# Order tables of a two-layer transformer kernel laid out anew, with self-score pairs beside cross-score pairs

### What is the reference?

```python
# layer 0: attention to a bank of 256 rows, three experts mixed by a router, a gate
nx = layer_norm(x, gamma, beta)
weights = softmax((nx @ Wq) @ (ctx @ Wk).T * C ** -0.5)
evidence = weights @ (ctx @ Wv)
combined = concat([nx, evidence, anchor])
probs = softmax(combined @ router_W + router_b)
h = silu(combined @ e_w1[e] + e_b1[e])
routed = sum over e of probs[e] * (h @ e_w2[e] + e_b2[e])
x = x + sigmoid(silu(combined @ gate_w1) @ gate_w2) * (routed @ out_w + out_b)
# layer 1: 16 heads of 16 channels
x = x + g1 * self_attention(modulated_norm(x))     # rolled windows of 128 tokens
x = x + g2 * cross_attention(modulated_norm(x), ctx)   # only the 16 largest scores of 256 per row
x = x + g3 * (silu(a) * b @ w_m2 + b_m2)           # a, b = halves of modulated_norm(x) @ w_m1
```

### Which lines change?

All five order tables are laid out anew, and the lags of several items with them (so, Y2, k2, q2, hT2 of TensorE among others). In TensorE's table each S1 item now stands directly next to an S2 item of the other two row tiles. The evictions of q1, k1, q2 and k2 on ScalarE also wait until the scores of the batch before have been written. The diff, cut:

```diff
 PE_ORDER = [
-    "hT1@1 M6@-2 evT@2 T2_14@-1",
-    "M7@-2 k1@1 q1@1",
-    "T2_15@-1 lgT@2 S2_1@0",
-    "PV2_3@-1 T2_0@0 S1_0@1 T2_1@0 v2@0",
-    "H0@2",
-    "S2_2@0 T2_2@0 lg@2 v1@1 T2_3@0 co@-1 T1_0@1 S1_1@1",
-    "T1_1@1 H1@2 ym0@-2 S2_3@0 T2_4@0 PV2_0@0 S1_2@1",
-    "T1_2@1 ym1@-2",
-    "H2@2 T1_3@1 hT3@-1 H3@2 S2_4@0 T2_5@0 PV1_0@1 T1_4@1 S1_3@1 T2_6@0 M0@-1",
-    "M1@-1 H6@2 T1_5@1 S2_5@0",
-    "Y0@2 T1_6@1 H4@2 M2@-1 T1_7@1 Y1@2",
-    "T2_7@0 PV1_1@1 T2_8@0 PV2_1@0 S2_6@0 T2_9@0",
-    "H5@2 so@1 T2_10@0 ctxT@3 M3@-1 g@2 T2_11@0",
-    "kp@3 nxT@3 M4@-1 S2_7@0",
-    "Y2@2 hT2@1 sc@3 T2_12@0 k2@1 PV2_2@0 q2@1 M5@-1 PT@3",
-    "T2_13@0 S2_0@1",
+    "T2_9@-1 so@0 Y2@1 T2_10@-1 M3@-2",
+    "PT@2 T2_11@-1 k2@0 S2_7@-1",
+    "hT2@0 evT@2 T2_12@-1 PV2_2@-1 q2@0 M4@-2 M5@-2 H0@2",
+    "S2_0@0 hT1@1 lgT@2",
+    "T2_13@-1 M6@-2 k1@1 T2_14@-1",
+    "q1@1 M7@-2 v1@1 T2_15@-1 S2_1@0",
+    "S1_0@1 PV2_3@-1 T2_0@0 v2@0 T2_1@0 H1@2",
+    "T1_0@1 co@-1 lg@2 S1_1@1 S2_2@0 T2_2@0 ym0@-2",
+    "H2@2 T2_3@0 H3@2 T1_1@1 ctxT@3",
+    "ym1@-2",
+    "Y0@2 T1_2@1 S2_3@0 S1_2@1 T1_3@1 hT3@-1 H6@2 T2_4@0 PV2_0@0 H4@2 T2_5@0 PV1_0@1 S1_3@1 S2_4@0",
+    "T1_4@1 M0@-1 Y1@2 T2_6@0 H5@2 T2_7@0 S2_5@0",
+    "T1_5@1 kp@3 M1@-1 T1_6@1 nxT@3 g@2",
+    "M2@-1 T1_7@1",
+    "PV2_1@0 T2_8@0",
+    "PV1_1@1 sc@3 S2_6@0",
 ]
 ACT_ORDER = [
...
-    "lg@2 e2_6@0 e1_4@1",
...
+    "e1_0@1 t2_1@0 e2_2@0 e1_1@1 e2_3@0 t1_0@1 H1@2 lg@2 t2_2@0 x16_0@0 e1_2@1 t2_3@0",
+    "e2_4@0 H2@2 H3@2 e1_3@1 t1_1@1 e2_5@0 ctxT@3",
...
 DVE_ORDER = [
...
-    "top12@0 so@1",
-    "st2@1 top13@0 M3@-1 zg@2",
...
+    "top11@0 M2@-1 O2_1@0 O1_1@1 nm@3 r2a_2@0",
+    "top12@0 so@1 p0@3 st2@1",
...
 POOL_ORDER = [
...
-    "H5@2 mk12@0 nrm2@1 rp2_2@0",
...
+    "mk11@0 gw2@0 mk12@0",
+    "",
+    "nrm2@1 rp2_2@0",
...
 SP_ORDER = [
...
-    "ctx@3 gate1@1",
...
+    "bias2@1 ctx@3",
...
@@ -684,6 +684,12 @@
                 act.wait_ge(dense_written, dense.at(name, b))
                 A(dst, halves(dense_bank(name, b)[:, :]), ACT.Copy).then_inc(ready.sem, 1)
 
+            def last_scores_read(k, b):
+
+                written = (S1_written, S2_written)[k - 1]
+                if b:
+                    act.wait_ge(written.sem, written.at(b - 1))
+
             for name, b in walk(ACT_ORDER):
                 k = int(name[-1]) if name[-1].isdigit() else 0
                 g = int(name.split("_")[1]) if "_" in name else 0
@@ -746,12 +752,14 @@
                 if name in ("q1", "q2"):
                     dst, bias, ready = ((q1T, bq1, q1_ready), (q2T, bq2, q2_ready))[k - 1]
                     act.wait_ge(dense_written, dense.at(name, b))
+                    last_scores_read(k, b)
                     for c in range(NC):
                         A(dst[:, c, :], dense_bank(name, b)[:, c * T:(c + 1) * T], ACT.Identity,
                           bias=bias[:, c:c + 1], scale=0.25).then_inc(ready.sem, 1)
                 if name in ("k1", "k2"):
                     dst, bias, ready = ((km1, bk1_half, km1_ready), (km2, bk2_half, km2_ready))[k - 1]
                     act.wait_ge(dense_written, dense.at(name, b))
+                    last_scores_read(k, b)
                     for c in range(NC):
                         for u in range(2):
                             A(dst[:, c, u, :], dense_bank(name, b)[:, c * T:(c + 1) * T], ACT.Identity,
```

More of the change, by code:

```diff
@@ L55 @@
-    "e2_4@0 e2_5@0 t1_1@1",
-    "e1_2@1 e1_3@1 H1@2 t2_4@0 R2_0@0 t1_2@1",
-    "lg@2 e2_6@0 e1_4@1",
[L58 to L66, removed]
+    "e2_14@-1 R2_2@-1 evT@2 q2@0 t2_12@-1",
@@ new lines @@
+    "M4@-2 e2_15@-1 M5@-2 H0@2 hT1@1",
+    "lgT@2 t2_13@-1 M6@-2 e2_0@0 x16_3@-1 k1@1 t2_14@-1",
+    "q1@1 M7@-2 e2_1@0 t2_15@-1 t2_0@0 R2_3@-1",
+    "e1_0@1 t2_1@0 e2_2@0 e1_1@1 e2_3@0 t1_0@1 H1@2 lg@2 t2_2@0 x16_0@0 e1_2@1 t2_3@0",
+    "e2_4@0 H2@2 H3@2 e1_3@1 t1_1@1 e2_5@0 ctxT@3",
+    "t1_2@1 t1_3@1 hT3@-1",
+    "e1_4@1 e2_6@0 t2_4@0 R2_0@0 H6@2",
+    "e1_5@1 e2_7@0 t2_5@0 H4@2 R1_0@1",
+    "e1_6@1 t1_4@1",
+    "M0@-1 t2_6@0 e2_8@0 e2_9@0 x16_1@0",
+    "t2_7@0 H5@2 t1_5@1 e1_7@1 kp@3 M1@-1 t1_6@1 e2_10@0 nxT@3 M2@-1",
@@ L67 @@
+    "t1_7@1 e2_11@0",
+    "t2_8@0 R1_1@1 R2_1@0 t2_9@0 sc@3 e2_12@0 g@2",
+    "t2_10@0 e2_13@0 x16_2@0 M3@-1",
+    "PT@3 t2_11@0 k2@1 hT2@1",
 ]
 DVE_ORDER = [
[L69 to L78, removed]
@@ L79 @@
-    "pr@2 mix@2 top10@0 st0@3 r1_1@1 r2b_1@0 Y0@2",
-    "top11@0 Y1@2 M2@-1 r2a_2@0 O1_1@1 O2_1@0",
-    "top12@0 so@1",
-    "st2@1 top13@0 M3@-1 zg@2",
-    "r2b_2@0 M4@-1 top14@0 Y2@2 x1@2 nm@3 st1@2",
-    "top15@0 O2_2@0 p0@3 M5@-1",
+    "top0@0",
+    "M6@-2 top1@0 M7@-2 r2b_3@-1 v1@1 m1_0@1 m1_1@1",
+    "top2@0",
+    "O2_3@-1 top3@0 v2@0 r2a_0@0 co@-1 m1_2@1 m1_3@1 st3@-1 lg@2",
+    "top4@0 ym0@-2 pr@2",
+    "r2b_0@0 top5@0 mix@2 r1_0@1 ym1@-2 st0@3 Y0@2",
+    "m1_4@1 top6@0 m1_5@1",
@@ L85 @@
+    "top7@0 r2a_1@0 O2_0@0 m1_6@1",
+    "top8@0",
+    "m1_7@1 O1_0@1 top9@0 Y1@2 M0@-1 r2b_1@0",
+    "top10@0 M1@-1 r1_1@1 zg@2",
+    "top11@0 M2@-1 O2_1@0 O1_1@1 nm@3 r2a_2@0",
+    "top12@0 so@1 p0@3 st2@1",
+    "Y2@2 top13@0 r2b_2@0 M3@-1",
+    "x1@2 top14@0 st1@2 O2_2@0",
+    "top15@0 M4@-1 r2a_3@0 M5@-1",
 ]
 POOL_ORDER = [
-    "mk15@-1 mk0@0 gw2@-1 rp2_3@-1",
-    "mk1@0",
-    "mk2@0 mk3@0 mk4@0 gw1@1 rp2_0@0 H0@2",
-    "",
-    "mk5@0",
-    "nrm3@-1 rp1_0@1",
-    "mk6@0 H1@2",
@@ L94 @@
[L94 to L98, removed]
-    "",
-    "H5@2 mk12@0 nrm2@1 rp2_2@0",
-    "",
-    "mk13@0 mk14@0 nrm1@2",
+    "mk15@-1 mk0@0 rp2_3@-1 mk1@0 H0@2",
+    "mk2@0 mk3@0 H1@2 nrm3@-1",
+    "mk4@0 rp2_0@0 mk5@0",
+    "",
+    "",
+    "H2@2 H3@2 rp1_0@1 nrm0@3",
+    "H6@2 mk6@0 mk7@0 H4@2",
+    "gw1@1",
+    "mk8@0 rp2_1@0",
+    "mk9@0",
+    "H5@2 rp1_1@1 mk10@0",
+    "mk11@0 gw2@0 mk12@0",
+    "",
+    "nrm2@1 rp2_2@0",
@@ L103 @@
+    "mk13@0 nrm1@2",
+    "mk14@0",
 ]
 SP_ORDER = [
-    "bias3@-1",
-    "ctx@3 gate1@1",
+    "",
+    "",
+    "bias2@1 ctx@3",
+    "",
+    "",
+    "",
+    "gate3@-1 store@-2 x@3",
     "",
@@ L110 @@
     "",
[L111 to L116, removed]
+    "gate1@2",
     "",
@@ L119 @@
     "bias1@2",
-    "",
+    "bias3@0",
 ]
```

### What does the profiler show before the change?

One profiled execution on the slowest core, in us unless ns is written; L12 is line 12 of the kernel. 1 busy time (PEld: TensorE's weight loads), 2 busy tenths in 40 slices (PEclk: granted clock), 3 DMA queues, 4 the chain that ended last, 5 costly groups with the idle time before them and its releaser, 6 DMA issues.

```text
span 1977.2 us, 36753 instructions
## 1 busy us (share of the span) xinstructions
PE 1911.5 (97%) x12200; PEld 1499.0 (76%) x12200; DVE 1437.6 (73%) x4926; ACT 1113.8 (56%) x3282; POOL 1332.2 (67%) x1116
## 2 busy tenths in 40 slices
PE   7799999999999999999999999999999999999887
PEld 6577777878778787877878787787878778787666
DVE  3222678787778778777877877787787778779994
ACT  0035666665665656566565656656565565656642
POOL 0054687867868666786866678686667868668772
PEclk9699999999999999999999999999999999999989
DMA  9300000000000000000000000000000000000000
GB/s 285 90 1 12 17 1 17 7 14 20 14 20 4 18 14 15 20 14 20 4 17 14 15 20 14 20 4 17 15 14 20 14 20 4 12 9 12 17 12 14
DMA packets 51201, 44.04 MB, mean 22 GB/s; under 512 B 17366, under 2 KB 47670, under 8 KB 50502
## 3 DMA queue, kind: packets, MB, share of 16 engines
q1 hardware_dynamic: 51014, 41.69, 7.2%
HBM read 37.38 MB, written 4.29 MB: 21 GB/s over the span
## 4 chain that ended last, share of the span: by engine, by line
PE 64%; DVE 26%; ACT 6%; issue 3%; POOL 1%; DMA 0%; SPq 0%; ACTq 0%; DVEq 0%; POOLq 0%
PE bank L1049 54%; PE bank L1192 6%; DVE work L996 3%; DVE work L943 3%; DVE work L1003 3%; DVE work L1000 3%; PE bank L1124 2%; DVE work L988 2%; DVE st L906 1%; DVE work L1033 1%; DVE work L1030 1%; DVE work L922 1%; DVE rstd L911 1%; ACT work L767 1%; ACT work L788 1%
## 5 line engine op out<-in xcount | busy, mean ns | idle before, releaser
L629 POOL TENSOR_SCALAR work<-work 128x512 f32<-128x512 f32 x256 | 390.0, 1523 | 251.3 <-DVE work L1003 248.8
L1049 PE MATMUL bank<-work,w 128*128 128x256 f32 (+1 forms) x1920 | 437.3, 381 | 0.8 <-ACT work L685 0.8
L1049 PE MATMUL bank<-work 128*32 128x128 f32 (+6 forms) x4444 | 401.0, 342 | 9.5 <-ACT work L788 4.3
L633 POOL TENSOR_TENSOR work<-work 128x512 f32<-128x512 f32 x256 | 329.5, 1287 | 99.3 <-ACT work L788 82.5
L1049 PEld LDWEIGHTS bank<-work,w 128*128 128x128 f32 (+1 forms) x1920 | 345.5, 183 | 62.1 <-issue 7.6
L988 DVE MAX8 work<-bank 128x8 f32<-128x256 f32 x512 | 193.1, 418 | 185.6 <-PE bank L1049 185.6
L1049 PEld LDWEIGHTS bank<-work 128*32 128x32 f32 (+3 forms) x4444 | 222.3, 135 | 100.4 <-issue 68.1
L794 ACT ACTIVATE work<-bank 128x512 f32<-128x512 f32 x256 | 154.1, 602 | 243.5 <-PE bank L1192 179.1
L1192 PEld LDWEIGHTS bank<-ident,work 128*128 128x128 f32 x1536 | 179.7, 141 | 103.8 <-issue 38.6
L1192 PE MATMUL bank<-ident,work 128*128 128x128 f32 x1536 | 240.1, 279 | 9.7 <-ACT work L794 6.6
L1049 PE MATMUL bank<-work,wm 128*128 128x256 f32 x1024 | 242.0, 383 | 1.5 <-ACT work L744 1.5
(11 more groups left out here) (138 smaller groups left out, 2881.6 us busy)
## 6 DMA issues: line engine op xcount, KB each, us to landing
bias_row<-gate_rows SPq DMA_DIRECT2D x48, 128.0 KB, 2.9
gate_row<-gate_rows SPq DMA_DIRECT2D x48, 128.0 KB, 2.9
ctx_in<-in_ctx_dram SPq DMA_DIRECT2D x16, 256.0 KB, 2.7
w<-in_L_xcond_e_w_dram SPq DMA_DIRECT2D x6, 512.0 KB, 6.5
work<-in_L_xcond_e_w_dram SPq DMA_DIRECT2D x6, 512.0 KB, 8.7
work<-in_L_xcond_w_ada_dram SPq DMA_DIRECT2D x1, 2304.0 KB, 8.4
wm<-in_L_xcond_w_m_dram SPq DMA_DIRECT2D x1, 2048.0 KB, 10.9
res<-in_x_dram SPq DMA_DIRECT2D x16, 128.0 KB, 2.1
```

The source lines that it names most:

```text
L629: g.tensor_scalar(s2[:, k % 2, :], s2[:, k % 2, :], 0.5 * REPLACED, None, ALU.is_le).then_inc(mask_ready.sem, 1)
L633: g.tensor_tensor(e, e, s2[:, k % 2, :], ALU.mult).then_inc(p2_ready.sem, 1)
L1049: return nc.tensor.matmul(out_, lhsT, rhs, start=(k == 0), stop=(k == n - 1))
```

### What were the times without the change?

| | before |
|---|---|
| median of 3 | 1978.26 us (1978.01 to 1979.03) |
| profiled execution | 1978.94 us, span 1977.2 us |
| granted TensorE clock, mean | 0.985 |
| TensorE matmuls busy | 1911.5 us, 97% of the span |
| VectorE, ScalarE, GpSimd busy | 1437.6, 1113.8, 1332.2 us |
| chain that ended last | PE 64%, DVE 26%, ACT 6%, issue 3% |

### Did it help?

New time over old: 0.9687, so faster.

The changed kernel takes 1916.43 us (median of 4, 1910.72 to 1917.76) against 1978.13 us before: a ratio of 0.9687, 95% interval 0.9662 to 0.9712.

What follows compares the result with a forecast made beforehand. The prediction took TensorE to bound the kernel in the steady part. From 1978 us it took off 26 us for overlapping score groups and added 6 us for new waits, giving 1958 us, range 1922 to 1984.

Steps and rivals of the forecast that it cites:

- TensorE bounds the kernel: Steady part, 463 to 1000 us: TensorE's matmuls cover 533 of 537 us, so only its work and new waits change the time.
- Row tiles of neighbouring items overlap, by one step: Four self-score/cross-score pairs a batch: one group's last step runs under the next's first, saving 1.6 us a batch, 25.6 us overall.
- the overlap of whole items: Alternative for the same four pairs a batch: whole groups overlap, saving 4 x 1.06 x 16 = 68 us.
- Where the cross scores follow, less is saved: Pairs with self scores first: saving of a quarter of 1.06, or 0.27 us, against 0.53 us with cross scores first.
- No term for changes of form: TensorE's way into and out of the row-tiled form around score items: the forecast's sum gave it no saving.
- New waits, 0.4 us a batch: TensorE's waits from tighter chains, self-attention output to transposes and softmax transposes: charged 0.4 us a batch, 6 us in all.
- The feared chain: Self-attention output to normalised rows and their transposes: about 9.3 us of other TensorE work against 10.5 us in the kernel before.
- the deeper front: Front stages run further ahead in the new tables; the forecast charged nothing for it.
- The rival, slower at 1997 us: Groups don't overlap and the shorter gap costs a 1.2 us wait each batch: about 1997 us; chance of slower 0.20.

### Why was the prediction wrong: right in direction, too small by more than half?

The forecast was 1958 us in a range of 1922 to 1984; the kernel takes 1916.4 us. The main cause of the 61.7 us is that each of the four self-score items of a batch now stands beside a cross-score item on other row tiles: with one transpose item put between the two of each pair the changed kernel took 1972.05 us, 55.6 us more. With the neighbours kept but both items on the same row tiles it took 1946.71 us. So 30.3 us come from tiles that work at the same time, and 25.3 us from being neighbours at all, with fewer changes into and out of the row-tiled form. The remaining 6 us are the rest of the new tables.

**TensorE bounds the kernel, so time is saved by what it has to do, and lost by its waits.** Right. It was 97% busy before and is 96% busy now. Its busy time fell from 1911.5 to 1839.2 us, and its idle time rose by 11 us.

**Row tiles of neighbouring items overlap, by one step.** Right in kind, wrong in size, and this is the first step that failed. The prediction let only the last step of one item run under the first step of the next, 0.53 us where the self scores follow and 0.27 us where they lead, 1.6 us a batch. The trace shows no such limit. In one pair the two cross-score tiles start at 893.056 and 893.063 us and the two self-score tiles at 893.070 and 893.076: each starts without regard to what the other tiles still have to do. The pair takes 1.07 us, the time of one item alone, where the same pair on two shared tiles takes 1.92 us. So the overlap is 0.85 us a pair, 3.4 us a batch where 1.6 had been put down. The prediction had named the overlap of whole items and its price, 68 us, and set it aside, though no row spoke against it. That the overlap by itself brought 30.3 us, near the 25.6 us of the forecast, is luck: part of the 0.85 us a pair was lost to waits and to a cross-score item that starts late. The forecast also counted 16 rounds; the pairs meet in 15.

**Where the cross scores follow, less is saved.** Wrong as put. With nothing to wait for, the order makes no difference: 1.09 us for such a pair in an early batch. Later the pair takes 1.4 to 1.8 us, since the cross scores wait for exponentials on ScalarE; in one batch these end at 905.97 us and the first record comes at 906.03.

**No term for changes of form.** This is the second step that failed: the way into and out of the row-tiled form was put at nothing. A stand-alone item of 1.06 us holds 0.85 us of matmul time; the rest, and about 0.1 us before its first record, goes with its standing alone. Neighbours on the same tiles, which overlap nothing, still saved 25.3 us over keeping them apart, 0.42 us for each of 60 pairs; in the steady rounds, where both kernels wait the same, it is 0.33 us a pair. That changes of form are what is saved there is an inference from these times; no run changes their number and nothing else. The Trainium skill, in "TensorEngine Tiling (Array Packing)", section "Key Properties", says that a change of tiling mode drains TensorE and that tiles operate independently. The trace agrees with both: with the second by the 1.07 us of a pair, with the first by the 0.1 us before an item.

**New waits, 0.4 us a batch.** The size was too small and the place wrong. The feared chain, from the self-attention output to the normalised rows, was done in time: it ended at 943.6 us, and the transposes that need it began at 945.9. They waited 0.67 us for another reason, the MLP product that had to be read out of their bank by VectorE. In eight rounds the steady waits grew from 5.5 to 10.3 us, 0.6 us a batch, and the late cross-score item comes on top. Nor was the deeper front free: the router transposes of the first batch start at 105.3 us where they started at 100.1.

**The rival, slower at 1997 us.** It needed the items not to overlap. They do, in each of the 60 pairs.

What the forecast didn't see at all is how much the room in the tables matters. With two self-score items moved up in the old tables and nothing else, both overlaps came, 2.09 us a batch, and the kernel took 1983.98 us, no faster than before (1979.13 us beside it): those items had covered the time in which ScalarE empties the single bank of the transposes, and 0.75 and 0.69 us of waits took their place. With two full-width items swapped in as cover it took 1971.55 us. With the cross-score items delayed to meet the self-score items it took 2093.78 us, though all four pairs overlapped: TensorE waited 8.2 us a round for other engines, where it had waited 0.8, and ran at the lower clock behind the two longest waits. The new tables are worth 6 us by themselves: 21 us of shorter rounds, less 4.7 us at the start and 9.7 us at the end of the run. But in the old tables two overlaps without cover paid nothing, and with cover 6.9 us. How lags, buffers and the added waits of ScalarE share in the 6 us was not tried.

### What carries over to other kernels?

Put matmuls with a short contraction (here 32 rows) that use different row tiles directly behind one another, across stages too, and count both the whole of the shorter item and the changes of form as saved: at most 1.06 us + 0.1 us for an item like these, and 55.6 us over 60 pairs, 0.93 us, in this kernel. Before moving an item, look at what its time covers: where transposes share one bank, the item between two of them is the time in which the bank is emptied. Move the item that nobody waits for, and bring in other work where it stood.

### What did the runs show of the hardware?

- Four row tiles run float32 matmuls side by side at full pace, at a granted clock of 1.00 (2.4 GHz): twelve records in 1.07 us, where the same twelve on two tiles take 1.92 us. Starts on neighbouring tiles are 7 ns apart.
- Matmuls on other tiles don't keep the order of the program. Around 982.7 us the first record of S2_2 starts at 982.743 us, while the second matmuls of S1_1, which stand ahead of it in the program, start at 983.245 and 983.252. The Trainium skill, in "TensorE: Matmul & The Clock Gate", section "The mechanism", tells of matmuls with strictly monotone starts and ends; here the starts differ from that, and the measurement decides. In this kernel the two kinds of scores signal on semaphores of their own, so neither relies on the other's order.
- The transposes lg, whose operand has three rows, run beside the pair behind them: lg, S1_1 and S2_2 together take 1.18 us (982.70 to 983.88).
- In the kernel before, where nothing could overlap, a stand-alone score item took 1.06 us whatever its shape, two matmuls of 512 columns or four of 256 (185 of 192 items; the others, all but one of them cross scores, took longer).
- With the cross scores delayed, TensorE stood idle for 2.82 and 2.77 us in a round. Right behind each of these waits sixteen full-width records took 5.2 us where they take 3.45 us at a granted clock of 1.00 (2.4 GHz); the granted clock was 0.79 from 960 to 968 us, so a part of it was at the lower level, 1.2 GHz. In the steady rounds of the other kernels it was 1.00.
